# A graph-network kernel: message clearing, edge weights and lane numbers are loaded elsewhere, and two steps of the edge pass change places

### What does this kernel compute?

```python
def _L0_gnn_ref(h, edge_index, edge_attr, distances, ...):
    gate = silu(edge_attr @ F1W + F1b) @ F2W + F2b
    gate = gate + (emb[atom_z[src]] * (emb[atom_z[dst]] @ adapt)).sum(-1, keepdims=True)
    cw = where(distances < CUT, 0.5 * (cos(pi * distances / CUT) + 1.0), 0.0)
    msg = gate * h[dst] * (cw * mj)[:, None]
    agg = segment_sum(msg, src, num_segments=N)
    ...                     # then four attention layers over the same edges
def _L1_gnn_ref(x, edge_index, edge_feat, ...):
    edge = concatenate([x[source], x[target], edge_feat], axis=-1)
    message = relu(relu(edge @ W1 + b1) @ W2 + b2) @ W3 + b3
    ...                     # segment mean of message over target
def _L2_gnn_ref(x, edge_index, edge_weights):
    norm = edge_weights / sqrt(deg[row] * deg[col])
    return segment_sum(x[row] * norm[:, None], col, num_segments=N)
# _L3: the same with self loops and no edge weight
x = _layernorm(x + _Ln(...))   # for n = 0..3
```

### What does the change do?

1. The 171 stores of zeros into `messages` leave the sync engine's stream in "keys". In "mlp", ScalarE issues 8 stores of the same 67 MB at the start of its stream, from a small zero tile that VectorE clears.
2. The edge weights are no longer stored on their own; they are appended to the rows of `edge_attrs` (640 bytes become 656). The copy of lane numbers in "hots" goes. In place of the two loads in "next1", ScalarE loads both at the very start of "mlp": 58,368 pieces of 16 bytes for the weights, and as many of 8 bytes for the lanes.
3. In "edges", TensorE's segment sum of the step before last moves from the middle of the step (m == 2) to its start. ScalarE's Sin moves from the end of its step to before the loop over m.

```diff
@@ keys, sync engine
-            with sp.Fori(0, ZEROS) as n:
-                sp.dma_start(k.msg.rearrange("(p u) w -> p (u w)", p=P)[:, bass.ds(n * ZW, ZW)], zeros[:, 0:ZW // 2].bitcast(BF16)).then_inc(s_out, 16)
-            sp.wait_ge(s_out, 16 * (13 + 2 * CHUNKS + ZEROS))
+            sp.wait_ge(s_out, 16 * (13 + 2 * CHUNKS))
@@ edges, sync engine
                     sp.dma_start(k.ea.rearrange("(u p) w -> p u w", p=P)[:, at, :], attr[p][:]).then_inc(s_kept[p], 16)
-                    sp.dma_start(k.weights[:, bass.ds(n * COL, COL)], wt[p][:]).then_inc(s_kept[p], 16)
@@ edges, tensor engine
             def step(n, s, t):
+                if live(n, 2):
+                    pe.wait_ge(s_val, n - 1)
+                    after(pe, s_ev, n - 2)
+                    pe.sem_inc(s_pe_turn, 1)
+                    for u in range(CHR):
+                        for c in range(GR):
+                            ins = mm(ps_s[:, u * (3 * RW):(u + 1) * (3 * RW)], hot_s[:, u * GR + c, :], val3[:, u * GR + c].rearrange("p j w -> p (j w)"),
+                                     start=(c == 0), stop=(c == GR - 1))
+                    ins.then_inc(s_seg, 1)
                 if live(n, 0):
                     pe.wait_ge(s_attr, n + 1)
...
                 for m in range(CHR + 2):
-                    if m == 2 and live(n, 2):
-                        pe.wait_ge(s_val, n - 1)
...
@@ edges, scalar engine
-                    a(wt[p][:], rows[b][:, :, WT], ACT.Copy)
-                    a(attr[p][:].rearrange("p u (c w) -> p (u c) w", w=RBF), rows[b][:, :, 0:RBF], ACT.Copy).then_inc(s_attr, 1)
+                    a(attr[p][:, :, GR * RBF:], rows[b][:, :, WT].rearrange("p (u c) -> p u c", c=GR), ACT.Copy)
+                    a(attr[p][:, :, 0:GR * RBF].rearrange("p u (c w) -> p u c w", w=RBF),
+                      rows[b][:, :, 0:RBF].rearrange("p (u c) w -> p u c w", c=GR), ACT.Copy).then_inc(s_attr, 1)
...
                     ins.then_inc(s_table, 1)
+                    act.wait_ge(s_arg, n + 1)
+                    a(cw[p][:], phase_[p][:], ACT.Sin, bias=half[:], scale=-np.pi / 6.0).then_inc(s_cos, 1)
                     after(act, s_seen, n - 1)
                     for m in range(CHR + 2):
...
-                    act.wait_ge(s_arg, n + 1)
-                    a(cw[p][:], phase_[p][:], ACT.Sin, bias=half[:], scale=-np.pi / 6.0).then_inc(s_cos, 1)
@@ hots, sync engine
-                    sp.dma_start(lanes[:, at, :], k.dloc_b.rearrange("(u p) c -> p u c", p=P)[:, at, :]).then_inc(s_lanes, 16)
-            sp.wait_ge(s_lanes, 32 * HALF)
-            sp.dma_start(k.lanes_d, lanes[:].rearrange("p u c -> p (u c)")).then_inc(s_listed, 16)
-            sp.wait_ge(s_listed, 16)
@@ attend, sync engine
-                        sp.dma_start(ea[b][:], k.ea.rearrange("(u p) w -> p u w", p=P)[:, at, :]).then_inc(s_load[b], 16)
+                        sp.dma_start(ea[b][:], k.ea.rearrange("(u p) w -> p u w", p=P)[:, at, 0:GR * RBF]).then_inc(s_load[b], 16)
@@ next_tables, sync engine
-            if stage == 1:
-                sp.dma_start(k.w_a[:], k.weights).then_inc(s_out, 16)
-                sp.dma_start(k.dloc[:], k.lanes_d).then_inc(s_out, 16)
-                sp.wait_ge(s_out, 32)
@@ mlp, scalar engine and vector engine
         def _(act):
 
+            act.dma_start(k.w_a[:].rearrange("p (u c) -> p u c", c=GR), k.ea.rearrange("(u p) w -> p u w", p=P)[:, :, GR * RBF:]).then_inc(s_extra, 16)
+            act.dma_start(k.dloc[:].rearrange("p (u c) -> p u c", c=GR), k.dloc_b.rearrange("(u p) c -> p u c", p=P)).then_inc(s_extra, 16)
+            act.wait_ge(s_blank, 1)
+            for u in range(0, NS, NS // 8):
+                act.dma_start(k.msg.rearrange("(p u) w -> p u w", p=P)[:, u:u + NS // 8, :], blank[:].unsqueeze(1).to_broadcast([P, NS // 8, GR * MSG])).then_inc(s_blanked, 16)
...
+            act.wait_ge(s_extra, 32)
+            act.wait_ge(s_blanked, 16 * 8)
...
+            v.memset(blank[:], 0.0).then_inc(s_blank, 1)
```

More of the change, by code:

```diff
@@ L63 @@
 KROW = F + 4
+EAROW = GR * RBF + GR
 EX = 6
 MSG = 3 * F
-ZW = 1536
-ZEROS = NS * GR * MSG // ZW
-assert ZEROS * ZW == NS * GR * MSG and ZW // 2 <= C // 2 * F
 KDOT = F + 2
@@ L882, in edge_pass @@
         rows = [ph.sb(f"rows{b}", [P, COL, REC]) for b in range(TURN)]
-        attr = [ph.sb(f"attr{b}", [P, CHR, GR * RBF]) for b in two]
-        wt = [ph.sb(f"wt{b}", [P, COL]) for b in two]
+        attr = [ph.sb(f"attr{b}", [P, CHR, EAROW]) for b in two]
         dl = [ph.sb(f"dl{b}", [P, CHR, GR], BF16) for b in two]
@@ L988, in _ @@
             for b in two:
-                sp.wait_ge(s_kept[b], 32 * (CHN // 2))
+                sp.wait_ge(s_kept[b], 16 * (CHN // 2))
                 sp.wait_ge(s_ohk[b], 16 * (CHN // 2))
@@ L1067, in step @@
                     act.wait_ge(s_rows[b], (t + 1) * (16 * COL))
-                    after(act, s_kept[p], halves(s, t) * 32)
-                    a(wt[p][:], rows[b][:, :, WT], ACT.Copy)
-                    a(attr[p][:].rearrange("p u (c w) -> p (u c) w", w=RBF), rows[b][:, :, 0:RBF], ACT.Copy).then_inc(s_attr, 1)
+                    after(act, s_kept[p], halves(s, t) * 16)
+                    a(attr[p][:, :, GR * RBF:], rows[b][:, :, WT].rearrange("p (u c) -> p u c", c=GR), ACT.Copy)
+                    a(attr[p][:, :, 0:GR * RBF].rearrange("p u (c w) -> p u c w", w=RBF),
+                      rows[b][:, :, 0:RBF].rearrange("p (u c) w -> p u c w", c=GR), ACT.Copy).then_inc(s_attr, 1)
                     after(act, s_scat[p], halves(s, t) * (16 * CHR))
@@ L1196, in dst_hots @@
         s_row, s_kept = ([ph.sem(f"{n}{b}") for b in two] for n in ("s_row", "s_kept"))
-        lanes, s_lanes, s_listed = ph.sb("lanes", [P, NS, GR], BF16), ph.sem("s_lanes"), ph.sem("s_listed")
         block = ph.block()
@@ L2155, in mlp_pass @@
         b1, b2 = ph.sb("b1", [HID, 1]), ph.sb("b2", [HID, 1])
+        blank = ph.sb("blank", [P, GR * MSG], BF16)
         xT, h1, h2 = ([ph.sb(f"{n}{b}", [P, COLS * P]) for b in range(2)] for n in ("xT", "h1", "h2"))
@@ L2158, in mlp_pass @@
         s_w, s_init, s_staged, s_step, s_join, s_turn = (ph.sem(n) for n in ("s_w", "s_init", "s_staged", "s_step", "s_join", "s_turn"))
+        s_blank, s_blanked, s_extra = (ph.sem(n) for n in ("s_blank", "s_blanked", "s_extra"))
         s_rows, s_load, s_used, s_sums, s_stored = ([ph.sem(f"{n}{b}") for b in range(2)] for n in ("s_rows", "s_load", "s_used", "s_sums", "s_stored"))
@@ L2455, in program @@
     k.raw, k.raw_d, k.edges_d = dram("raw", [EP, REC]), dram("raw_d", [EP, REC_D]), dram("edges_d", [EP, EF])
-    k.ea, k.krow = dram("edge_attrs", [NS * P, GR * RBF]), dram("key_rows", [NS * P, GR * KROW])
+    k.ea, k.krow = dram("edge_attrs", [NS * P, EAROW]), dram("key_rows", [NS * P, GR * KROW])
     k.sloc_a, k.dloc_b = dram("src_lanes", [NS, W], BF16), dram("dst_lanes", [NS * P, GR], BF16)
@@ L2463, in program @@
     k.msg = dram("messages", [NS * P, GR * MSG], BF16)
-    k.weights, k.lanes_d = dram("edge_weights", [P, NS * GR]), dram("dst_lanes_by_lane", [P, NS * GR], BF16)
     k.neutral = dram("neutral", [1, F])
@@ L2529, in program @@
         k.tail = sb("tail", [P, F])
+        k.w_a, k.dloc = sb("w_a", [P, NS * GR]), sb("dloc", [P, NS * GR], BF16)
         next_tables(nc, k, 0, out, i)
@@ L2532, in program @@
         collect(nc, k, 0, k.sum, F, k.tail[:, 0:F], k.agg2, False, "collect_mlp")
-        k.w_a, k.dloc = sb("w_a", [P, NS * GR]), sb("dloc", [P, NS * GR], BF16)
         k.agg = k.agg2
```

### What does the profiler show before the change?

How to read it: one execution, slowest core, us unless ns; L and a number is a source line. 1 busy time by engine, 2 the same in 40 slices (tenths; PEclk the granted TensorE clock), 3 DMA queues, 4 the chain that set the end, 5 groups by cost and what they waited for, 6 DMA issues and landing times. The chain is left out here.

```text
span 21982.2 us, 410317 instructions
## 1 busy us (share of the span) xinstructions
PE 11946.2 (54%) x123074; PEld 9288.4 (42%) x123074; DVE 12945.9 (59%) x36090; ACT 3963.8 (18%) x10817; POOL 9341.4 (42%) x10949
## 2 busy tenths in 40 slices
PE   1000166666666559957984896599335445533333
PEld 1000033333333158846883786588323333323323
DVE  4054055555555749965994898399622333256858
ACT  0000022222222032213222221322112222211010
POOL 5677655555555023312330332133154444456270
PEclk9985555555555579968996998699666666655656
DMA  8976433333334253325333432533211111123434
GB/s 65 95 181 127 56 41 41 41 42 40 42 41 41 58 162 86 86 51 158 86 81 98 116 85 56 154 86 86 61 38 38 41 40 37 39 83 121 130 115 129
DMA packets 2329007, 1742.85 MB, mean 79 GB/s; under 512 B 766175, under 2 KB 2135543, under 8 KB 2327830
## 3 DMA queue, kind: packets, MB, share of 16 engines
q1 hardware_dynamic: 1580122, 941.54, 17.2%
q0 software_dynamic: 309216, 536.66, 14.9%
q10 hardware_dynamic: 439512, 262.80, 5.8%
HBM read 1108.68 MB, written 693.50 MB: 82 GB/s over the span
## 5 line engine op out<-in xcount | busy, mean ns | idle before, releaser
L592 POOL DMA_INDIRECT attend_rows<-key_rows,attend_fetch_now x1824 | 1764.2, 967 | 1048.0 <-POOL attend_fetch_now L1569 729.2
L592 POOL DMA_INDIRECT edges_rows<-raw,edges_perm_now x1824 | 1853.1, 1016 | 737.2 <-issue 522.7
L1709 DVE TENSOR_SCALAR attend_hot<-iota,attend_sloc_now,attend_share 128x128 f32<-128x128 f32 x7296 | 1950.3, 379 | 5.0 <-PE attend_seg L1631 5.0
L592 POOL DMA_INDIRECT keys_rows<-table,keys_staged x1564 | 1682.4, 1076 | 555.3 <-issue 474.8
L1631 PE MATMUL attend_seg<-attend_rows,attend_hot 128*128 128x49 f32 x14592 | 1807.1, 277 | 10.9 <-DVE attend_hot L1709 7.8
L592 POOL DMA_INDIRECT mlp_xin<-table,mlp_staged x1564 | 1520.0, 972 | 499.1 <-issue 463.3
L1631 PEld LDWEIGHTS attend_seg<-attend_rows,attend_hot 128*128 128x128 f32 x14592 | 1717.2, 193 | 12.2 <-issue 12.2
L1612 PE MATMUL attend_top<-identb,attend_s_lo 128*128 128x128 bf16 x7296 | 1686.9, 315 | 0.0
L1612 PE MATMUL attend_top<-identb,attend_s_hi 128*128 128x128 bf16 x7296 | 1647.5, 309 | 5.2 <-issue 5.2
L2267 DVE COPY mlp_val<-mlp_ps 128x192 f32<-128x192 f32 (+1 forms) x414 | 143.4, 346 | 2274.6 <-remote 1335.2
L598 POOL DMA_INDIRECT messages<-spread_out,spread_place_now x912 | 1200.5, 1316 | 394.5 <-issue 339.2
(11 more groups left out here) (514 smaller groups left out, 27236.7 us busy)
## 6 DMA issues: line engine op xcount, KB each, us to landing
key_rows<-expand_out ACTq DMA_DIRECT2D x304, 624.0 KB
attend_ea<-edge_attrs SPq DMA_DIRECT2D x912, 160.0 KB
tally_rows<-messages SPq DMA_DIRECT2D x152, 864.0 KB, 4.8
expand_oht<-dst_hots SPq DMA_DIRECT2D x304, 384.0 KB, 3.5
attend_oht<-src_hots SPq DMA_DIRECT2D x912, 128.0 KB
raw<-keys_rows ACTq DMA_DIRECT2D x46, 1445.0 KB
messages<-keys_zeros SPq DMA_DIRECT2D x171, 384.0 KB
spread_oht<-src_hots SPq DMA_DIRECT2D x152, 384.0 KB
```

Source lines behind the costliest of these rows:

```text
L592: return nc.gpsimd.indirect_dma_start(out=out, out_offset=None, in_=table, in_offset=bass.IndirectOffsetOnAxis(ap=index, axis=0))
L1709: ins = v.tensor_scalar(hot[three][:, u, c, :], k.iota[:], sloc_now[three][:, e:e + 1], share[three][:, u, c:c + 1], ALU.is_equal, ALU.mult)
```

### What were the times without the change?

| | |
|---|---|
| measured time | 21983.86 us |
| profiled execution, own time | 21983.86 us |
| its span | 21982.2 us |
| mean granted TensorE clock | 0.709 of full speed |
| busy share PE / DVE / ACT / POOL | 54% / 59% / 18% / 42% |
| edges stage | about 2629 to 7190 us |
| mlp stage | about 16000 to 19280 us |
| POOL instructions in 1500 to 2000 us, in 2000 to 2500 us | 342, 378 |
| granted clock in 3000 to 7000 us, in 16500 to 19000 us | 0.50, 0.67 to 0.68 |
| DMA share in 16500 to 19000 us | 0.15 |

### What happened to the run time?

Run time went up by 0.74%.

The changed kernel took 22125.28 us (median of 5 runs, 22088.46 to 22142.28), the kernel before beside it 21944.15 us (21929.4 to 21992.52). The ratio is 1.0074, with a 95% interval of [1.0056, 1.009]: slower, by about 0.7%, where 22660 us (3.1% slower) had been forecast.

What follows compares the result with a forecast made beforehand. The prediction took the held head of ScalarE's stream in the MLP pass as the dearest place: 235 + 235 + 350 - 49, about +770 us. Sum: 21984 + 770 - 40 (keys, hots) - 50 (edges), about 22660 us, range 22150 to 23050.

Steps and rivals of the forecast that it cites:

- The head of ScalarE's stream in the MLP pass holds the pass: MLP pass: ScalarE, which takes every transpose out of PSUM, is held by its ten DMA issues; about +770 us.
- The price of a small piece: Head of the MLP pass: 4.0 ns a row from keys' copies, so weights and lanes cost about 235 us each.
- The zeros: Head of the MLP pass: eight stores of 67 MB take 400 us, 350 us of them before ScalarE is let go.
- What is hidden: Head of the MLP pass: ScalarE's first activation falls 49 us after the stage starts, so 49 us of hold is hidden.
- What is taken away was hidden: Keys and the end of hots: the gathers set keys' pace, so removing the work returns at most 40 us.
- Edges stays about equal: Edges: segment sum leaves one stretch but waits for split values at its new place; within 1 us a step, -50 us.
- The opposite case: MLP pass and edges: queue accepts ten DMAs without holding ScalarE, edges gains 1.16 us a step; about 21680 us, faster 0.10.

### Why the direction was right and the size wrong

- **The head of ScalarE's stream in the MLP pass holds the pass: right, and the main cause.** ScalarE takes every transpose out of PSUM, and it stood still in ten DMA issues for 258.8 us (0.46 + 43.46 + 214.90). TensorE couldn't even begin: the signals that mark the first PSUM buffers as free stand behind those issues in ScalarE's stream, and its first transpose came 1.1 us ahead of ScalarE's first activation. That activation moved from 50 to 260 us after the start, and the pass grew from 3380.4 to 3545.3 us, by 164.9 us; the whole kernel by 181 us between medians, ratio 1.0074. With the same zeros in 19 stores, one in each turn of the loop, the pass took 3395.1 us and the kernel 21918 us, beside 21927 us of the kernel before. So the cost is the string of issues that wait, and not the 67 MB.

- **The price of a small piece: this step failed.** The prediction took 4.0 ns a row from the ten copies of edge attributes in keys and put the two loads of 58,368 pieces at 235 us each, 470 us. They took 43 and 38 us: 0.74 and 0.66 ns a piece. Of the 605 us by which the cost of the pass was overestimated (770 against 165), these two loads are 388. The copies were no measure for them. They write 160-byte rows into DRAM, 500 bytes apart; put at the quiet head of the MLP pass, the same copies took 54 to 56 us each (2.7 to 2.8 ns a row), stores of such rows from SBUF 50 us (2.5 ns), and loads of such rows into SBUF 0.8 and 1.3 ns a row. Two thirds of the 4.0 ns came with the kind of copy, above all with the write into DRAM; the last third was there only in keys, and that it is the traffic of that stage is inferred, not tried by itself. The Trainium skill, "DMA: Bandwidth & Descriptors", section "Specifications", sets 512 bytes as the least transfer for the full rate and says that below it the engines read, modify and write. The traces agree on the rate for writes into DRAM: 19,968 rows of 160 bytes stored from SBUF in 50 us are 64 GB/s, and rows of 1152 bytes ran at 325 GB/s. That the engines read back what they write over, no run shows.

- **The zeros: mis-sized as well.** They were put at 400 us, 350 of them ahead of ScalarE's release, from 171 stores that had taken 662 us in keys. In the quiet pass each store of 8.4 MB took 25.7 us, 205 us for the eight, and 176 us of them (214.9 less the 38.5 us of the lanes' load) passed before ScalarE was let go: 174 us less than predicted. With the zeros alone moved, the issues held ScalarE for 186 us.

- **What is hidden was taken too small.** The prediction subtracted 49 us, the time until ScalarE's first activation before. But issues that held ScalarE for 259 us cost the pass 165 us, and with the zeros alone 186 us cost 96: 90 to 94 us are hidden. In the first 49 us the first buffer fills anyway. During the rest of the hold GpSimd fills the second as well, so the first is worked off faster afterwards: from TensorE's first transpose of the first buffer to its first of the second it took 48.1 us, and 88.2 us before. GpSimd's wait until the first buffer is free again tells most of the cost: 27.6 us before and 195.3 us after, 167.7 us more for a pass 164.9 us longer. It doesn't tell all. With the two loads alone that wait was 27.9 us and the pass 9.8 us longer, with the zeros spread 25.9 us and 14.7 us longer, and with nine more DMAs of small rows behind the two loads it was 325 us longer and the pass 349 us. Where these 10 to 24 us arise stays open.

- **The two parts don't add up, as the queue is in order.** The zeros alone cost the pass 96.4 us and the loads alone 9.8 us, together 106 us, and both in one kernel 164.9 us. The 80 us of small pieces are nearly free by themselves and dear ahead of the zeros: they move ScalarE's first activation from 188 to 260 us after the start, and the pass grows by 68.5 us more.

- **What is taken away was hidden: right.** In keys the start of edges came at 2577 to 2629 us in five kernels with the zeros in keys (mean 2602) and at 2584 to 2619 in three without them (mean 2598): no gain that can be told. Hots with its sums took 433 to 438 us with the copy of lanes and 429 us without it. Together that is within the 40 us that the prediction allowed.

- **Edges stays about equal: right, though the one trace seemed to say otherwise.** That trace had edges 68.6 us shorter, where 50 had been forecast. Other kernels with the old order took 4512 to 4561 us, and another with both moves 4548, so the difference lies mostly in the spread between runs. The mechanism was read rightly: TensorE's segment sum, moved from the middle of its step to the start, leaves the path between the one-hots and the next dot, but at the start of the step it must wait for VectorE (1258 us in total over the stage), and the transposes and the first-layer matmul fall behind it into the gap that they used to leave. One detail was missed: it waits also until VectorE has read the last sums (`parts`) out of PSUM, which in the step looked at ended 0.7 us after the split values.

- **The opposite case, a queue that takes all ten DMAs without holding ScalarE, didn't come about.** In these traces the queue took one large DMA at once (0.46 us) and the next only when that one was worked off. With one store in each turn, 143 us apart, each but the first, which stood behind the loads, was issued in 0.378 us, and this is how the condition could have been met.

### What carries over to other kernels?

A DMA issue is nearly free only while the queue has nothing large ahead of it: in every run here a second one held the engine until the first was worked off. So a string of big background stores is best spread so far apart that each finds the queue empty, as the run with 19 stores shows; an engine that the stage doesn't need is the other way, not tried here. Price pieces by a transfer of the same direction, piece size and neighbourhood; a 160-byte row written into DRAM cost nearly four times an 8-byte piece loaded into SBUF, and two to three times a 160-byte row loaded. Cost a hold by how long the buffer's first user makes its producer wait, which told it here to within 24 us, and not by the hold's length, and don't book a stage's difference between two traces before other runs show how far the same code spreads.

### What did the runs show of the hardware?

- Small pieces into SBUF are cheap: 58,368 pieces of 16 bytes in 43.4 us and as many of 8 bytes in 38.4 us, while GpSimd's gathers beside them kept their pace of one in 1.26 us.
- Stores from SBUF to DRAM in rows of 1152 bytes ran at 325 GB/s and left GpSimd's gathers at one in 1.26 us. The Trainium skill, "DMA: Bandwidth & Descriptors", section "Specifications", puts the limit of DRAM for one core at about 358 GB/s; 325 is 91% of it.
- Stages with the same code differ between profiles: the changed kernel and the one with its zeros spread have the same edges stage and the same four attention layers, and took 4492 and 4548 us for the one, 8157 and 8108 us for the other. The MLP pass in kernels that left it alone took 3380.4, 3378.4 and 3382.1 us, within 4 us.
